# Two weight remainders of the first expert move from VectorE to GpSimd

## What was changed

The remainders of quarters 0 and 1 are computed on GpSimd between the first early scatter and the entries of tile 13, in place of VectorE, where they stood before and after the choice of tile 15.

```diff
@@ gpsimd
             enter(12)
             y_rows(15)
             scatter_early(0)
+            rest_of(pool, 0, 0)
+            rest_of(pool, 0, 1)
             enter(13)
             enter(14)
             enter(15)
@@ vector
             norm_3(15)
             place_group(5)
-            rest_of(dve, 0, 0)
             take_scores(15)
             choose(15)
-            rest_of(dve, 0, 1)
             pick_group(6)
             count(6)
             weigh_group(6)
```

## The program it belongs to

```python
scores = jnp.einsum('btd,ed->bte', x, Wg)
topk_s, topk_i = jax.lax.top_k(scores, 2)
probs = jax.nn.softmax(topk_s, axis=-1)
w = jnp.einsum('btk,btke->bte', probs, onehot)      # onehot of topk_i
for e in range(8):
    h = silu(jnp.einsum('btd,hd->bth', x, W1[e])) * jnp.einsum('btd,hd->bth', x, W2[e])
    y = y + w[..., e:e + 1] * jnp.einsum('bth,dh->btd', h, W3[e])
```

## The kernel as it stood

| what | before |
|---|---|
| median of 3 runs | 687.13 us (686.92 to 689.09) |
| profiled execution, its span | 688.25 us, 686.5 us |
| busy: TensorE, VectorE, ScalarE, GpSimd | 88%, 66%, 56%, 43% |
| ScalarE writes high parts of quarters 0 and 1 | 389.84 us, 2.11 us in all |
| GpSimd issues the first early scatter | 390.50 us, 1.63 us |
| TensorE, third early block's down product | 398.31 us, 4.52 us |
| first slot rows' load issued | 411.63 us |
| first gather of the main loop issued | 415.53 us |

### Profiler output for the unedited kernel

How to read it: one execution, slowest core, us unless ns; L and a number is a source line. 1 busy time by engine, 2 the same in 40 slices (tenths; PEclk the granted TensorE clock), 3 DMA queues, 4 the chain that set the end, 5 groups by cost and what they waited for, 6 DMA issues and landing times.

```text
span 686.5 us, 15332 instructions
## 1 busy us (share of the span) xinstructions
PE 605.1 (88%) x4551; PEld 510.8 (74%) x4552; DVE 451.4 (66%) x945; ACT 386.3 (56%) x866; POOL 292.3 (43%) x278
## 2 busy tenths in 40 slices
PE   3999999999999999999687744589999999999981
PEld 2777788877787778887565424489999999999970
DVE  4766989999899999899987542324444453535330
ACT  4657777887778887778878912323333242424210
POOL 1222213332146322365751352546565674747431
PEclk9999999999999999999998765889999999999995
DMA  8700011011111131111331143447474765653522
GB/s 323 260 2 2 32 63 63 32 63 47 47 63 44 51 112 48 62 54 41 97 128 56 33 159 70 116 106 201 85 206 76 206 149 138 150 136 68 91 47 31
DMA packets 26767, 64.50 MB, mean 94 GB/s; under 512 B 5328, under 2 KB 5328, under 8 KB 24656
## 3 DMA queue, kind: packets, MB, share of 16 engines
q1 hardware_dynamic: 17328, 44.19, 18.7%
q0 software_dynamic: 9392, 19.70, 15.2%
HBM read 45.24 MB, written 18.78 MB: 93 GB/s over the span
## 4 chain that ended last, share of the span: by engine, by line
PE 78%; issue 7%; DMA 4%; ACT 4%; DVE 3%; POOL 1%; SPq 0%; POOLq 0%; ACTq 0%; DVEq 0%
PE qk_ps L521 11%; PE qk_ps L523 10%; PE qk_ps L522 10%; PE t L527 6%; PE att L608 4%; PE vp L521 4%; PE vp L523 4%; PE vp L522 4%; PE att L521 3%; PE att L522 3%; PE att L523 3%; PE att L613 3%; PE att L600 3%; PE qk_ps L527 2%; PE att L619 2%
## 5 line engine op out<-in xcount | busy, mean ns | idle before, releaser
L521 PE MATMUL qk_ps<-wbig,xnT_hi 128*128 (+1 forms) x400 | 147.6, 369 | 18.4 <-issue 11.9
L522 PE MATMUL qk_ps<-wbig,xnT_hi 128*128 (+1 forms) x400 | 140.6, 352 | 0.0
L523 PE MATMUL qk_ps<-wbig,xnT_lo 128*128 (+1 forms) x400 | 140.5, 351 | 0.0
L521 PEld LDWEIGHTS qk_ps<-wbig,xnT_hi 128*128 128x128 f32 x400 | 77.3, 193 | 26.3 <-issue 22.1
L523 PEld LDWEIGHTS qk_ps<-wbig,xnT_lo 128*128 128x128 f32 x400 | 77.2, 193 | 5.8
L522 PEld LDWEIGHTS qk_ps<-wbig,xnT_hi 128*128 128x128 f32 x400 | 77.5, 194 | 4.0
L259 POOL TENSOR_TENSOR yT<-num,rden 128x512 f32<-128x512 f32 x16 | 21.4, 1338 | 131.3 <-issue 112.2
L886 ACT ACTIVATE scratch<-att,nb 128x128 f32<-128x128 f32 x256 | 73.6, 393 | 2.7 <-DVE nb L1270 2.7
L1088 ACT ACTIVATE kA<-qk_ps 128x352 f32<-128x352 f32 x34 | 15.8, 464 | 100.1 <-PE qk_ps L523 100.1
L1588 DVE TENSOR_TENSOR qT<-qk_ps,kA 128x352 f32<-128x352 f32 x34 | 17.8, 525 | 81.0 <-ACT kA L1088 81.0
L348 POOL TENSOR_TENSOR holdp<-holdp 128x1 f32<-128x1 f32 x68 | 13.3, 196 | 104.1 <-PE t L527 79.6
(11 more groups left out here) (200 smaller groups left out, 1520.9 us busy)
## 6 DMA issues: line engine op xcount, KB each, us to landing
wraw<-w_moe SPq DMA_DIRECT2D x16, 1088.0 KB, 5.2
vT<-ctxT SPq DMA_DIRECT2D x16, 256.0 KB, 2.7
ctx_rows<-ctx SPq DMA_DIRECT2D x16, 256.0 KB, 3.0
y_out<-xres SPq DMA_DIRECT2D x16, 256.0 KB, 2.1
x3n_rows<-x3n SPq DMA_DIRECT2D x16, 256.0 KB, 2.0
xres<-x SPq DMA_DIRECT2D x2, 1536.0 KB, 13.9
scratch<-w_qkv SPq DMA_DIRECT2D x4, 512.0 KB, 7.7
scratch<-w_qkv SPq DMA_DIRECT2D x1, 1024.0 KB, 11.0
```

The costliest lines, as they stand in the source:

```text
L521: pe.matmul(dst, hi[:, k, :], w_hi, start=first, stop=False)
L522: pe.matmul(dst, hi[:, k, :], w_lo, start=False, stop=False)
L523: return pe.matmul(dst, lo[:, k, :], w_hi, start=False, stop=last)
```

## Expected

The prediction took TensorE, working through its queue in order, to bound the kernel around 397 to 404 us. With 0 us removed from the path and 0 added, it forecast 687.2 us, range 686.3 to 688.4.

## Measured

New time over old: 1.0056, so slower.

The kernel became slower: 692.07 us median with the change against 688.95 us before (10 runs each, in the same comparison), a ratio of 1.0056 with a 95% interval of 1.0035 to 1.0077. The ratios here are worked out from the single runs and aren't the quotients of the medians (here 1.0045). The profiled execution of after spans 691.8 us, that of before 686.5 us.

A forecast was written before the change was run, and what follows sets the result against it.

The forecast's parts named there:

- TensorE bounds the stretch, and its in-order queue sets when the last addresses come: Around 397 to 404 us, the last tile's placing queues behind the third early block's down product, 4.52 us, to 402.83.
- The 2.55 us taken from VectorE gain nothing, as they only lengthen a wait: On VectorE, removing subtractions of 1.28 and 1.27 us only lengthens the place row's idle 1.74 us to about 4.3.
- GpSimd has an idle gap of 5.4 us in which two subtractions of 2.55 us fit: On GpSimd, subtractions run from 392.1 to about 397.3 us, inside 5.42 us idle before tile 13's addresses at 397.55.
- The last address doesn't move, so nothing behind it does: 0 us added to the path: VectorE's address at 404.46 stays, so tile 15's entries, slot rows, first gather and main loop stay; at most some tenths.
- slow case: Subtractions take 5 us each on GpSimd, tile 15's entries come about 2.8 us late: 689.9 us; slower by over 0.3%, 0.07.

## Looking back

### Why the prediction was wrong

It forecast no change, 687.2 us within 686.3 to 688.4; the kernel takes 692.07 us where the one before takes 688.95. Of the 4.9 us between forecast and time, 1.8 lie in its starting point, a median of three runs (687.13) where ten runs of the same kernel have 688.95. The other 3.1 us are the change, and this part is about them.

**The main cause.** While GpSimd's two subtractions read SBUF (392.31 to 397.84 us), a VectorE instruction with both inputs in SBUF couldn't start. The one that met it was the count of tiles 13 and 14, 128x8: its first instruction took 4.0 us in place of 0.17. Behind it in VectorE's order stood the normalisation of the last tile, behind that TensorE's transposes and scores of that tile, and behind those, in TensorE's order, the third early block's down product, which the rest of the kernel waits for. That product began 2.86 us later than before, counted in each trace from the transposes of y in front of the second early block's down product. With the subtractions left on GpSimd, but one input of the count and that of the last normalisation in PSUM and the weights put behind that normalisation, the kernel took 688.58 us against 689.04, a ratio of 0.9992: no loss was left in the time. With memsets of 6.94 us in all in the place of the subtractions, and VectorE's subtractions kept, the count took 0.37 us and the kernel 688.65.

The Trainium skill states this rule on its page "SBUF — State Buffer", section "Who interferes with whom": a VectorE instruction with two SBUF inputs contends with a GpSimd instruction that reads SBUF, and not with one that only writes it. The runs agree with both halves: the count took 4.21 us beside subtractions and 0.37 us beside memsets.

Step by step:

- *TensorE bounds the stretch, and its in-order queue sets when the last addresses come.* Right for the kernel before and for the end of the stretch: VectorE's last placing is still released by TensorE. Ahead of the third product it holds no longer after the change, as TensorE itself waits for VectorE there, 2.24 us for the count and 0.54 for the normalisation.
- *The 2.55 us taken from VectorE gain nothing, as they only lengthen a wait.* The runs agree. VectorE's wait ahead of the last placing grew from 1.74 to 3.84 us (4.3 were forecast). With the subtractions on GpSimd and the hold of the count taken away by PSUM inputs, the kernel was no faster clear of noise (0.9980 to 1.0004). With GpSimd's subtractions added and VectorE's kept, there was a loss all the same, 691.84 us against 689.04, a ratio of 1.0034.
- *GpSimd has an idle gap of 5.4 us in which two subtractions of 2.55 us fit.* Nearly right in size: they took 5.53 us in place of 5.1, and began 1.05 us behind the start of the scatter's issue in place of 1.63. (The sum 392.1 + 5.1 is 397.2, where 397.3 is written; nothing hangs on it.) GpSimd was free before VectorE's addresses came, so the longer time itself delayed no entry.
- *The last address doesn't move, so nothing behind it does: 0 us added to the path.* This step failed. The forecast kept the third down product's start where it was in the trace before, and it moved by 2.86 us; the first entry of tile 15, which waits for the last address, came 18.01 us behind the transposes of y in place of 14.07. The prediction took GpSimd's gap as free since GpSimd had nothing else to do, and asked only whether VectorE would slow GpSimd down (its slow case, 689.9 us). It gave no price to what GpSimd would do to VectorE, whose instructions in those 5.5 us lead to TensorE's next work: the first count instruction took 4.0 us, and the normalisation behind it started 2.58 us after its scale was ready.

The prediction's slow case had the subtractions stretched to 5 us each and tile 15's entries late through GpSimd's queue. That wasn't the way: GpSimd was idle for 4.11 us ahead of those entries.

The trace of before held the warning. This is its timeline of GpSimd and, in the second fence, of VectorE at an earlier place:

```profile
365.94 1.65 POOL L270 TENSOR_TENSOR xres<-xres,ctx_rows 128x512 f32<-128x512 f32 x1 [6.18 <-DVE kn L1178]
```

```profile
365.77 0.68 DVE L1363 SCALAR_TENSOR_TENSOR den_sb<-scratch,pq 128x512 f32<-128x512 f32 x1
366.37 1.23 DVE L1225 TENSOR_SCALAR den<-e 128x2 f32<-128x2 f32 x1
...
400.93 0.15 DVE L1225 TENSOR_SCALAR den<-e 128x1 f32<-128x1 f32 x1
```

An instruction of two columns, with its one input and its output in SBUF, takes 1.23 us and ends at 367.60, where GpSimd's addition ends at 367.59; elsewhere the same line takes 0.15 us. And GpSimd's addition takes 1.65 us where its mean is 1.32, having begun while VectorE's `den_sb` ran. An instruction with two SBUF inputs shows it too: at 350.80, `gap<-omax,kT` (128x512) took 1.57 us where its median is 0.68, beside a GpSimd product that ran from 349.77 to 351.83.

**The size.** The third down product ended 3.81 us later than before in the profiled execution; 2.86 us are its later start, 0.95 us its own length, 5.47 us in place of 4.52. (The two spans are 5.3 us apart, so this pair of executions differs elsewhere too; the medians are 3.1 us apart.) The stretches of TensorE after (us, busy us and count, granted clock, DMA share, GB/s) show the clock:

```profile
394.00:396.00 2.00, 1.73 (x4) 1.00 0.61 101
...
400.00:402.00 2.00, 1.56 (x9) 0.69 0.01 1
402.00:404.00 2.00, 2.00 (x4) 0.50 0.01 1
404.00:406.00 2.00, 2.00 (x3) 0.50 0.03 1
```

The same of before:

```profile
398.00:400.00 2.00, 2.00 (x7) 0.60 0.01 0
400.00:402.00 2.00, 2.00 (x4) 0.55 0.02 1
402.00:404.00 2.00, 1.40 (x8) 1.00 0.22 27
```

Before, too, the third product ran mostly near the lower level (0.60 and 0.55), but it ended at 1.00; after the change it ran at the lower level, 0.50 or 1.2 GHz, for longer. The down product ahead of it, partly at 2.4 GHz, was faster in return (3.66 us in place of 4.57), but TensorE then stood idle for 2.24 us waiting for VectorE's count, and that gain was lost. Where the clock falls differs between kernels: with the subtractions added and VectorE's kept, the third product took 4.46 us at about the same late start (10.95 us behind the transposes of y). So the late start is the part that is shown; that the clock adds to it in every execution isn't.

### What to carry to other kernels

A gap on GpSimd isn't free while VectorE works: read what VectorE runs in that gap, where its operands lie, and what waits for it. A tiny instruction of two SBUF inputs can stand still until a long GpSimd instruction that reads SBUF has ended; put the long one where VectorE is idle or off the path, cut it to end before VectorE's next critical instruction (one remainder alone on GpSimd took 687.82 us against 689.04), or give the critical VectorE instructions an input in PSUM.

### What the runs showed of the hardware

- The hold isn't set by the size of the held instruction: one of 8 columns took 4.0 us in the changed kernel, one of 2 columns 2.12 us where the subtractions were added on GpSimd and kept on VectorE. It ends with the GpSimd work, 0.04 us behind it in the changed kernel.
- Two subtractions queued with no wait between them held VectorE through both (4.0 us). When the second waited for the first one's semaphore, as it did with the subtractions added and VectorE's kept, VectorE got three small instructions in between, and the next instruction with two SBUF inputs was held again.
- VectorE instructions with one input went on beside the subtractions where it or the output lay in PSUM (in the kernel with PSUM inputs the normalisation from PSUM took 0.81 us, the copy to PSUM 0.68 us), and so did the statistics, reading one input from SBUF (0.69 us in the changed kernel, as before). A `tensor_scalar` from SBUF to SBUF was held, by subtractions (1.19 us for 2 columns, with PSUM inputs elsewhere) and by memsets (1.03 us for 4 columns).
- It goes the other way as well: with the subtractions added and VectorE's kept, GpSimd's issue of an indirect DMA took 1.79 and 1.86 us when it fell on VectorE's two-input subtraction, and 0.98 us between them. The Trainium skill, on its page "SBUF — State Buffer", section "Who interferes with whom", infers that such an instruction of VectorE leaves the writing of descriptors alone. In these rows the issue as a whole was longer; whether its descriptors waited or another part of it, the rows don't tell.
